# Reordered norms, a moved bias transfer and more identity products in a one-core decoder layer

## What was changed

- The bias transfer of sequence 0, which GpSimd issued at the last transposition of that sequence's feed-forward rows, is issued at the first hidden tile; that of sequence 1 stays where it was.
- The transposes of normalised rows of sequence 1 come three pauses and a pair of butterfly mixes later; those of sequence 3 come after eight pauses instead of three.
- The first two products of the second butterfly matrix ("down") come after the first distances and no longer before them.
- Two identity products ("idle") stand behind each of the first four of the last projections of sequence 0.
- The warm-up at the start has 22 products instead of 16. The late one has 16 instead of 10, and is done twice: when the last but one mark of the path is there, and again at the last one.

```diff
--- before.py
+++ after.py
@@ -218,7 +218,7 @@
     wexp = [("w_exp", i) for i in range(4)]
     (s0, n0), (s1, n1) = half_parts("x", "turn_x", 0, 0)
     plan = s0 + s1[:2] + n0[:3] + s1[2:] + n0[3:] + n1[:3] + [("coef", 0), ("coef", 1)] + n1[3:] + [("bits",), ("coef", 2)] + side[:4]
-    plan += flat([a, c] for a, c in zip(side[4:] + values(0)[:3], links)) + values(0)[3:] + wexp + both(0)
+    plan += flat([a, c, ("idle", 2)] for a, c in zip(side[4:], links)) + flat([a, c] for a, c in zip(values(0)[:3], links[4:])) + values(0)[3:] + wexp + both(0)
     norm_x = lambda b: norm_units("x", b)
     qk = lambda b: [("qk", b, i) for i in range(8)]
     with_values = lambda last, b: last[:-2] + [last[-2] + values(b)[:1], last[-1] + values(b)[1:2]]
@@ -226,7 +226,7 @@
 
     nx, links = norm_x(1), chain(1)
     fill = (flat([up[2 * i], up[2 * i + 1], context[i]] for i in range(B)) + nx[:2] + order[:1] + nx[2:4] + order[1:2] + nx[4:5]
-            + order[2:3] + pairs(0, 8)[:1] + order[3:] + nx[5:6] + pairs(0, 8)[1:2] + nx[6:] + pairs(0, 8)[2:] + turns(1)
+            + order[2:3] + pairs(0, 8)[:1] + order[3:] + nx[5:6] + pairs(0, 8)[1:2] + nx[6:] + [("pause",)] * 3 + turns(1)[:2] + pairs(0, 8)[2:3] + turns(1)[2:] + pairs(0, 8)[3:]
             + two(pairs(0, 9), qk(1)) + [("bias",)] + flat([a, w] for a, w in zip(qk(1)[4:], w1)) + links[:1])
     steps = steps_of(0)
     plan += flat(spread(steps[:-3], fill)) + flat(with_values(steps[-3:-1], 1)) + both(1) + steps[-1]
@@ -236,7 +236,7 @@
     fill = (w[:1] + links[1:2] + w[1:2] + links[2:3] + nx[:2] + links[3:4] + nx[2:4] + links[4:5] + v[2:3] + nx[4:5] + links[5:6] + v[3:]
             + nx[5:6] + links[6:] + w[2:3] + nx[6:] + p9[:1] + w[3:] + p9[1:] + ns0[:2] + turns(2)
             + two(qk(2)[:2], p8[:2]) + ns0[2:4] + two(qk(2)[2:4], p8[2:]) + ns0[4:5] + two(qk(2)[4:6], p7[:2]) + ns0[5:6] + qk(2)[6:] + ns0[6:]
-            + p7[2:] + [("pause",)] * 2 + [("turn_s", 0, 0), ("turn_s", 0, 1)] + down[:2] + [("dist", 0, 0)] + down[2:])
+            + p7[2:] + [("pause",)] * 2 + [("turn_s", 0, 0), ("turn_s", 0, 1), ("dist", 0, 0)] + down)
     steps, hb = steps_of(1), half_back(1, 0)
     plan += flat(spread(steps[:-8], fill, {**value_due(1), **wo_due(0)}))
     plan += flat(with_values(spread(steps[-8:-1], hb[:5] + [("turn_s", 0, 2), ("turn_s", 0, 3)] + hb[5:6] + [("pause",)] * 2 + [("dist", 0, 1)] + hb[6:]), 2))
@@ -262,7 +262,7 @@
 
     steps, nx, v, hb = steps_of(2), norm_x(3), values(2), half_back(1, 1)
     third = (spread(steps[:LEAD], hb[:4] + v[2:3] + hb[4:9] + v[3:] + hb[9:], value_due(2))
-             + spread(steps[LEAD:-8], nx[:5] + [("pause",)] * 5 + nx[5:6] + [("pause",)] + nx[6:] + [("pause",)] * 3
+             + spread(steps[LEAD:-8], nx[:5] + [("pause",)] * 5 + nx[5:6] + [("pause",)] + nx[6:] + [("pause",)] * 8
                       + turns(3) + qk(3), {u: n - LEAD for u, n in value_due(2).items()})
              + with_values(steps[-8:-1], 3) + [both(3) + steps[-1]])
     steps, v, h0, h1 = steps_of(3), values(3), half_back(2, 0), half_back(2, 1)
@@ -818,7 +818,7 @@
                                 pool.wait_ge(s_dist_out[b - 1][h][way], 16)
                     pool.memset(BACK[b][2][0:SPAN, 0:EDGE], BIG)
                     pool.memset(BACK[b][2][0:SPAN, EDGE + L:], BIG).then_inc(s_edge, 1)
-                elif kind == "turn_f" and u[1] < PAIR and u[2] == 3:
+                elif u == ("hidden", 0, 0, 0) or u == ("turn_f", 1, 3):
                     b = u[1]
                     pool.wait_ge(s_bias, 1)
                     pool.wait_ge(s_rest[b], 16)
@@ -1371,7 +1371,9 @@
                     if item_of[u] >= 2 and begins:
                         pe.wait_ge(s_free[bank(*u)], item_of[u] // 2)
                     W = psW[:, bank(*u)]
-                if kind == "context":
+                if kind == "idle":
+                    warm(u[1])
+                elif kind == "context":
                     if u[1] == 0:
                         pe.wait_ge(s_ctx_in, 16)
                     for k in range(KD):
@@ -1487,8 +1489,9 @@
                     _, b, i = u
                     if (b, i) == (PAIR, TT // 4):
                         pe.wait_ge(s_gelu, hidden_of[PAIR, 1, 0])
-                        pe.wait_ge(s_path, B // PAIR * T // GRP)
-                        warm(LATE_WARM)
+                        for marks in range(2):
+                            pe.wait_ge(s_path, B // PAIR * T // GRP - 1 + marks)
+                            warm(LATE_WARM)
                     for late in range(2):
                         pe.wait_ge(s_pt_in[b][late], 16 * WAYS)
                     for j in range(2):
@@ -1535,7 +1538,7 @@
 
 N_IDENT = 2
 N_CONST = 5 + N_IDENT + PAIR * WAYS
-EARLY_WARM, LATE_WARM = 16, 10
+EARLY_WARM, LATE_WARM = 22, 16
 ARENA_WORDS = 29216
 
 FROM_LEFT = [W_BLK] + list(range(W_BLK - 1)) + list(range(W_BLK, 32))
```

## The program it belongs to

```python
x = x + attn(layernorm(x), Wq, Wk, Wv, Wo)      # A = (q k^T)^2 * causal mask; o = (A v) / (sum(A) + eps) @ Wo
x = x + align(ctx, layernorm(x))                # D = |ctx_i - x_j|; R = DTW(D); backtrack; add ctx rows along the path
x = x + ffn(layernorm(x), ...)                  # butterfly(W_exp) -> gelu -> butterfly -> W_con, with biases
```

## Where the time went without the edit

| what | value |
|---|---|
| time, median of 3 runs | 817.03 us (816.66 to 818.24) |
| the profiled execution's own time | 810.96 us |
| its span | 809.2 us |
| TensorE busy | 746.3 us (92%) |
| VectorE busy | 489.3 us (60%) |
| ScalarE busy | 425.0 us (53%) |
| GpSimd busy | 154.8 us (19%) |
| mean granted TensorE clock | 0.973 of full speed |
| chain that ended last, by engine | PE 65%, DVE 20%, ACT 6%, DMA 4% |

### One profiled run, no edit

How to read it: one execution, slowest core, us unless ns; L and a number is a source line. 1 busy time by engine, 2 the same in 40 slices (tenths; PEclk the granted TensorE clock), 3 DMA queues, 4 the chain that set the end, 5 groups by cost and what they waited for, 6 DMA issues and landing times.

```text
span 809.2 us, 12216 instructions
## 1 busy us (share of the span) xinstructions
PE 746.3 (92%) x4011; PEld 380.9 (47%) x4011; DVE 489.3 (60%) x1965; ACT 425.0 (53%) x623; POOL 154.8 (19%) x335
## 2 busy tenths in 40 slices
PE   8898899999998989789999989889999948999998
PEld 6353333354333445233334333554584636468467
DVE  7634945433797323598999898747899884131001
ACT  2147677766876665858767778625303210440320
POOL 3211243232223111312331223010010010200200
PEclk9899999999999999989999999989999988999999
DMA  5582253251344130223530232242531141101001
GB/s 180 190 234 85 79 144 111 104 139 39 93 157 144 22 92 3 61 71 124 172 118 17 87 103 49 52 78 57 105 56 21 35 68 27 13 1 40 13 14 39
DMA packets 57129, 65.46 MB, mean 81 GB/s; under 512 B 21279, under 2 KB 36307, under 8 KB 57067
## 3 DMA queue, kind: packets, MB, share of 16 engines
q1 hardware_dynamic: 49643, 54.20, 23.0%
q0 software_dynamic: 5344, 8.39, 5.7%
q10 hardware_dynamic: 2080, 2.10, 0.8%
HBM read 37.17 MB, written 27.50 MB: 80 GB/s over the span
## 4 chain that ended last, share of the span: by engine, by line
PE 65%; DVE 20%; ACT 6%; DMA 4%; issue 4%; POOL 0%; SPq 0%; DVEq 0%; ACTq 0%; POOLq 0%
PE psO L1353 15%; PE psS L1336 14%; PE psW L1530 8%; PE psS L1520 7%; PE psW L1405 6%; ACT ARENA L898 4%; PE psW L1412 4%; PE psW L1428 3%; DVE FOLD L1035 3%; DVE FOLD L1093 2%; PE psW L1396 2%; PE psW L1442 2%; DMA MORE<-dist 1%; DMA dist<-ARENA 1%; DVE FOLD L1033 1%
## 5 line engine op out<-in xcount | busy, mean ns | idle before, releaser
L898 ACT ACTIVATE ARENA<-psS 128x1024 f32<-128x1024 f32 (+3 forms) x384 | 300.3, 811 | 95.0 <-PE psS L1336 91.9
L1336 PE MATMUL psS<-ARENA 96*128 96x512 bf16 (+3 forms) x768 | 188.0, 334 | 14.1 <-ACT ARENA L898 13.1
L805 POOL TENSOR_SCALAR_AFFINE_SELECT ARENA<-ARENA 128x256 f32<-128x256 f32 x256 | 114.3, 462 | 361.7 <-ACT ARENA L898 360.0
L1353 PE MATMUL psO<-ARENA 128*32 128x512 f32 (+3 forms) x1536 | 167.8, 510 | 3.8 <-POOL ARENA L805 3.0
L1336 PEld LDWEIGHTS psS<-ARENA 96*128 96x128 bf16 x768 | 56.5, 98 | 190.5 <-ACT ARENA L898 110.4
L1530 PE MATMUL psW<-W2E,ARENA 128*128 128x256 f32 x512 | 111.8, 379 | 1.8 <-DVE X L1207 1.4
L1530 PEld LDWEIGHTS psW<-W2E,ARENA 128*128 128x128 f32 x512 | 96.7, 189 | 17.5 <-DVE X L1207 1.8
L963 ACT ACTIVATE ARENA<-psS,BEFF 128x512 f32<-128x512 f32 x64 | 43.7, 688 | 89.7 <-PE psS L1520 89.6
L1405 PE MATMUL psW<-XX,ARENA 128*128 128x512 f32 x128 | 66.6, 619 | 2.9 <-DVE ARENA L1195 2.9
L1353 PEld LDWEIGHTS psO<-ARENA 128*32 128x32 f32 x1536 | 30.6, 109 | 67.0 <-issue 43.7
L1520 PE MATMUL psS<-XX,MIXA 128*128 128x512 f32 x128 | 56.2, 593 | 0.7 <-ACT XX L918 0.7
(11 more groups left out here) (151 smaller groups left out, 783.8 us busy)
## 6 DMA issues: line engine op xcount, KB each, us to landing
ARENA<-qk_parts SPq DMA_DIRECT2D x192, 128.0 KB, 2.7
qk_parts<-ARENA SPq DMA_DIRECT2D x16, 768.0 KB, 3.4
X<-in_x POOLq DMA_DIRECT2D x3, 1024.0 KB, 6.6
dist<-ARENA SPq DMA_DIRECT2D x1, 2560.0 KB, 8.7
MORE<-dist SPq DMA_DIRECT2D x16, 160.0 KB, 2.2
out<-X ACTq DMA_DIRECT2D x2, 1024.0 KB, 4.7
out<-BIAS POOLq DMA_DIRECT2D x2, 1024.0 KB, 10.4
out<-ARENA POOLq DMA_DIRECT2D x8, 256.0 KB, 4.4
```

What stands on the lines that cost most here:

```text
L805: pool.affine_select(out=blk, in_=blk, compare_op=ALU.is_ge, fill=0.0, base=0, pattern=[[0, 2], [1, P]], channel_multiplier=-1).then_inc(s ...
L898: nc.scalar.activation(A[:, (2 * G + a) % A_PAIRS, :, 0:N], psS[:, a, :, 0:N], ACT.Square).then_inc(s_sq, 1)
L1336: ins = nc.tensor.matmul(psS[:, a, j, 0:N], KST[0:STACK, g % 2, 2 * a + j, kt * P:(kt + 1) * P], QST[0:STACK, g % 2, 2 * a + j, q0:q0 + N] ...
L1353: ins = nc.tensor.matmul(psO[32 * j:32 * j + 32, o % 2, q0 - qc * HALF:q0 - qc * HALF + N], V1[:, kt, GH * g + j], A[:, (2 * G + j // 2) % ...
```

## Timing with the edit

The edit saved 1.5% of the run time.

| | before | after |
|---|---|---|
| time, median | 816.85 us (812.99 to 818.24) | 805.62 us (801.17 to 807.0) |
| the profiled execution's own time | 810.96 us | 804.99 us |
| its span | 809.2 us | 803.2 us |
| TensorE busy | 746.3 us (92%) | 753.5 us (94%) |
| mean granted TensorE clock | 0.973 | 0.978 |

The changed kernel takes 0.9849 of the time before (95% interval 0.9819 to 0.9879), which would be 12.4 us of 818; between the two medians above it is 11.2 us. Either way the gain is clear of noise, and less than 2%. The ratios of this document leave out three runs that lay more than 1.5% above the fastest run of their kernel, one with the later transposes of sequence 1 alone and two with those of sequence 3 alone. TensorE is busy 7.2 us longer: the added identity products are counted there, so its busy share tells nothing of the gain.

The account below looks back on a forecast made before the run. TensorE was taken to set the order up to about 550 us, its waits passing to VectorE's last alignment pass and the end. Savings 3.0 + 6 + 2 = 11 us, less 3 us, gave 8 us net: 809.0 us, range 804.0 to 814.0.

Parts of the forecast that it names:

- Norms: TensorE's transposes wait 11.2 us for normalised rows; later transposes of sequences 4 and 2, counted from one, save 6 us.
- Bias transfer: GpSimd's masks sit behind the residual rows' transfer; moving the bias transfer behind the last mask removes TensorE's 3.0 us wait.
- Butterfly products: Moved behind the distances, they save most of their 2.3 us wait; counted as 2 us in the sum.
- Identity products: Eight between projections cost at most 3.4 us against 2.9 us of waits; the late second sixteen fit or delay about 2 us.
- 3 us taken off for waits that come back: In attention VectorE and ScalarE are nearly as loaded, so part of each gap returns at their next wait: 3 us off.
- the 11 us before the deduction: Sum of the forecast savings: 3.0 us bias transfer, 6 us norms, 2 us butterfly products.
- The way to a slower time: Moved bias transfer meets distance tables' transfer, holds up alignment, both warm-ups overrun: 4 us more than saved, 821 us; slower 0.07.

## Review

### Why the prediction was right

The forecast was 8 us less, 809.0 us within 804 to 814; measured were 11.2 us less between the medians, 805.62 us, a ratio of 0.9849 (0.9819 to 0.9879). The sign, the size and the kind of cause held: waits of TensorE in attention that are passed on to the end. Of the places, the norms were weighted wrongly, and the price of a wait was set too low. The terms, one by one:

- **The main cause is the order of the fill**, and in it the later transposes of sequence 1. With the later transposes of sequences 1 and 3 and the later butterfly products alone the kernel took 809.93 us, 0.9894 of the time before, 8.7 us less; with the later transposes of sequence 1 alone 813.66 us, 0.9945, 4.5 us less. With the bias transfer moved alone it took 813.94 us, 0.9947; with the identity products alone 816.47 us, 0.9973, which is not clear of no change. The order, the transfer and the identity products add up to 1.86%; all of it together gave 1.51% (1.21 to 1.81), and the intervals of the parts leave that difference open.
- **Norms, 6 us forecast.** The two parts alone gave 4.5 and 1.6 us, so the sum holds, but by two errors that cancel, which is luck. The forecast leaned on the longest wait, 4.40 us before the transposes of sequence 3. With that part alone the kernel took 0.998 of the time before, with an interval that includes no change: ScalarE meets the same norm earlier and waits 1.88 us there, TensorE stands behind it for 1.83 us and then runs partly at half clock, and the projections that were put off make a later stretch 3.3 us longer. The gain came from sequence 1, whose wait was called the smaller: alone 0.9945, by 2.3 us of wait and by a granted clock that stays full where it had been 0.83.
- **Bias transfer, 3.0 us forecast.** Alone it gave 4.3 us (2.3 to 6.4), and taking it back out of the changed kernel cost 5.5 us. The missing term is the clock: in five of six profiles with the 3 us wait TensorE went on at 1.2 GHz for a while behind it. From just before the wait to the start of the last alignment pass, kernels without the wait took 19.3 us, the one traced with the wait and full clock 22.3 us, those with half clock behind it 23.8 to 25.0 us. So the wait was sized rightly, 3.0 us, and the clock adds 1.5 to 2.6 us that the forecast put at nothing.
- **Butterfly products, 2 us forecast.** What the order gave beyond the two norms is 8.7 - 4.5 - 1.6 = 2.6 us, a difference within the noise of its parts. In the traces steps 0 to 37 of sequence 1's attention, in which they stood, shorten from 93.4 to 90.9 us and the following ones lengthen from 39.5 to 40.3 us, 1.7 us net. They were not run alone, so their size is not shown.
- **Identity products, near neutral.** They held to that: the first products along the path wait for the path's transfer as before, and the projections between which the others stand follow each other every 3.40 us with them and without them where the clock is full. TensorE still waits 0.5 to 0.8 us for VectorE before each, so the added products only fill a wait.
- **3 us taken off for waits that come back.** The traces bear the deduction out roughly: TensorE's waits for ScalarE's squares of the scores grew from 13.1 to 15.8 us, to 15.0 us with the later transposes of sequence 3 alone and to 13.4 us with those of sequence 1 alone. So it is mostly at sequence 3 that the gap came back. That 11.2 us came, as much as the 11 us before the deduction, means that other terms were too small; the clock behind the waits is the one that the runs show.
- **The way to a slower time** did not happen: the bias transfer is issued at 528.97 us in the trace after, and the distances' transfer that follows takes 5.32 us as before (5.33 us).

That the two traces show 6.0 us and not 11.2 us is the trace of before: its execution (810.96 us) reached the middle of sequence 0's attention at 109.7 us. The kernel with the transfer moved alone and the one with the later transposes of sequence 3 alone, with the same instructions up to there, reached it at 116.7 and 117.9 us. Of the 7.0 us to the first of these, 4.4 us are one wait of TensorE, 2.02 against 6.37 us; why it was short in that execution stays open.

### What to carry to other kernels

Price a wait in front of TensorE by the stretch behind it too, in the rows of the granted clock: a wait of 3.0 us cost 4.5 to 5.6 us here where half clock followed it and 3.0 us where it did not, and shortening another by 2.3 us gave 4.5 us (1.8 to 7.1). Before counting on a longer lead for a consumer, follow every in-order engine on which its producer stands: giving TensorE other work while it waits for a norm gains little if ScalarE meets the norm's square root earlier and blocks there: taking away the longest wait, 4.40 us, gave 0.998 of the time (0.9949 to 1.0011). A queue that issues transfers and also computes should meet a transfer's wait only after its last urgent piece of work: GpSimd's 5.42 us wait for a transfer held back its masks and with them TensorE for 3.0 us. The Trainium skill, page "DMA: Bandwidth & Descriptors", section "SWDGE vs HWDGE vs iDMA", states that accumulating transfers go by GpSimd alone. The bias transfer accumulates, so by that only its place in the order could change; no run here tries another queue.

### What the runs showed of the hardware that was not expected

- Executions of one kernel differ by more than some of the parts: the kernel before took 810.96 to 821.12 us, and the first 110 us alone differ by 7.0 us between two traces with the same instructions there. They differ in where the granted clock falls (1.00 and 0.68 from 8 to 24 us) and in when the transfer that fills the distance tables is issued (57.38 and 62.23 us). The clock there does not decide the second: in a third trace it was 1.00 too, and VectorE still waited 7.61 us for that transfer.
- 22 identity products at the start, which end 0.24 us before the first transposes in the trace after, did not keep the clock full: from 8 to 24 us it was 0.79, against 1.00 in the trace of before with 16 products and an idle 1.43 us there. Over the eight traces the number of products does not decide it: 1.00, 1.00, 0.68, 0.57 and 0.57 with 16, and 0.79, 0.68 and 0.68 with 22. The trace after:

```profile
8.00:24.00 16.00, 15.03 (x66) 9.81 (x64) 10.29 (x46) 3.57 (x7) 1.47 (x6) 0.79 0.33 104
```
